# Second cross attention: queries turned and multiplied around the second half of the weighted rows

### Which function is being tuned?

```python
def _L1_xattn_ref(hidden_states, encoder_hidden_states, Wq, Wk, Wv, Wo, gq, gk):
    ...
    q = (hidden_states @ Wq).reshape(B, Sq, H, D)
    k = (encoder_hidden_states @ Wk).reshape(B, Skv, H, D)
    v = (encoder_hidden_states @ Wv).reshape(B, Skv, H, D)
    q = rmsnorm(q, gq)
    k = rmsnorm(k, gk)
    scores = jnp.einsum('bqhd,bkhd->bhqk', q, k) * scale
    attn = jax.nn.softmax(scores, axis=-1)
    out = jnp.einsum('bhqk,bkhd->bqhd', attn, v)
    out = out.reshape(B, Sq, H * D)
    return out @ Wo
...
x = x + _L1_xattn_ref(_layernorm(x, axis=-1), ctx_1024, L1_xattn_Wq, L1_xattn_Wk, L1_xattn_Wv, L1_xattn_Wo, L1_xattn_gq, L1_xattn_gk)
```

### Which lines change?

In steps that have no key banks (all of the last sequence, heads 13 to 15 of the others, and all heads but head 1 of the first two sequences, 61 steps in all) TensorE turns the queries between the two halves of the weighted rows and multiplies them right after the second half, ahead of pair 6 and of the query bank. ScalarE's copies of the two follow its copies of pairs 4 and 5, ahead of that of pair 6. Where such a step has no query bank either, the maxima are turned in the next step, after the first pair of scores and the turned weighted rows.

```diff
@@ -2180,6 +2180,15 @@
             return [x for x in out if x[0] == "S"] if h < H - 1 else []
         return [x for x in out if x[0] == "S" or (x[0] == "K" and h < KT and not early(b)) or (x[0] == "Q" and h in QSTEP)]
 
+    def short(b, h, more):
+
+
+        return (early(b) or not more or h >= KT) and not (h == 1 and more)
+
+    def late_max(b, h, more):
+
+        return short(b, h, more) and "Q" not in order(b, h, more)
+
     def fills_before(b):
 
         return NQU + PAIRS + b * (FILLS - NKU) if early(b) else b * FILLS + (NQU + PAIRS - EARLY * NKU)
@@ -2535,20 +2544,22 @@
                         unit_squares("K0")
                         exponentials(1)
                         scores(4, 5)
+                        if short(b, h, more):
+                            if more or h < H - 2:
+                                columns(qT[:, :], pQ[:, 0, :], q_event(b, h, "T", more), gg[:, 0:1])
+                                columns(qe[:, sp_, :], pQ[:, 1, :], q_event(b, h, "E", more))
+                            scores(6)
+                            queries(h)
+                            continue
                         unit_squares("K1")
                         scores(6)
                         if h == 1 and more:
                             columns(xnT[:, :, :], pQ[:, :, :], q_event(b, h, "X", more))
-                        if more or h < H - 2:
-                            columns(qT[:, :], pQ[:, 0, :], q_event(b, h, "T", more), gg[:, 0:1])
+                        columns(qT[:, :], pQ[:, 0, :], q_event(b, h, "T", more), gg[:, 0:1])
                         unit_squares("K2")
-                        if h >= KT:
-                            queries(h)
-                        if more or h < H - 2:
-                            columns(qe[:, sp_, :], pQ[:, 1, :], q_event(b, h, "E", more))
+                        columns(qe[:, sp_, :], pQ[:, 1, :], q_event(b, h, "E", more))
                         unit_squares("K3")
-                        if h < KT:
-                            queries(h)
+                        queries(h)
                     if not more:
                         columns(pe_c[:, :], pQ[:, 0, :], q_event(b, H - 1, "P", more) + 1)
 
@@ -2684,6 +2695,8 @@
                             for t in range(TB):
                                 last = pe.transpose(pQ[:, 0, t * P:t * P + P], pe_q[:, t, :], k.ident[:, :])
                             last.then_inc(q_filled, 1)
+                        if h and late_max(b, h - 1, more):
+                            max_T(n)
                         pair(1)
                         pe.wait_ge(mdiag_ready, n + 1)
                         pe.matmul(pM[:, 1, :], ones_bf[:, :], mdiag[:, :, :], start=True, stop=True).then_inc(shift_psum, 1)
@@ -2697,23 +2710,28 @@
                         weighted(0)
                         if h < KT and more:
                             pair(5)
+                        if short(b, h, more):
+                            if more or h < H - 2:
+                                queries_T(n + 2, sp_, q_event(b, h, "T", more))
+                            weighted(1)
+                            if more or h < H - 2:
+                                queries_e((h + 2) % H, q_event(b, h, "E", more))
+                            pair(6)
+                            queries(h)
+                            if ahead and not late_max(b, h, more):
+                                max_T(n + 1)
+                            continue
                         keys("K1")
                         weighted(1)
                         pair(6)
                         if h == 1 and more:
                             x_columns(b + 1, q_event(b, h, "X", more))
-                        if more or h < H - 2:
-                            queries_T(n + 2, sp_, q_event(b, h, "T", more))
+                        queries_T(n + 2, sp_, q_event(b, h, "T", more))
                         keys("K2")
-                        if h >= KT:
-                            queries(h)
-                        if more or h < H - 2:
-                            queries_e((h + 2) % H, q_event(b, h, "E", more))
+                        queries_e((h + 2) % H, q_event(b, h, "E", more))
                         keys("K3")
-                        if h < KT:
-                            queries(h)
-                        if ahead:
-                            max_T(n + 1)
+                        queries(h)
+                        max_T(n + 1)
                     if not more:
                         n, event = b * H + H, q_event(b, H - 1, "P", more) + 1
                         pe.wait_ge(pe_ready, n)
```

### What did one profiled run look like?

The page is one execution under the profiler, slowest core; times in us unless marked ns, Lnnn a source line. Parts: engine busy times, 40 slices in busy tenths (PEclk is TensorE's granted clock), DMA queues, the critical chain, the costliest instruction groups (busy, mean ns, idle before and its releaser), DMA issues. The chain is left out here.

```text
span 4605.9 us, 77430 instructions
## 1 busy us (share of the span) xinstructions
PE 4071.2 (88%) x26947; PEld 2892.1 (63%) x26947; DVE 2931.9 (64%) x5335; ACT 2627.2 (57%) x5477; POOL 1155.4 (25%) x783
## 2 busy tenths in 40 slices
PE   7749999999976699567999999999999999999798
PEld 4435555555534486224777777777778777788644
DVE  4457777777745324775666666666666667666575
ACT  4427777777764424434666666666666666666200
POOL 0035655556513403571000012111111112100000
PEclk9959999999998899768999999999999999999799
DMA  0000000000003387200000000000000000000000
GB/s 25 21 8 8 9 9 9 9 9 9 2 18 148 109 268 262 69 0 15 1 15 1 8 8 1 15 1 16 1 1 15 1 15 1 1 1 1 8 0 18
DMA packets 89089, 130.80 MB, mean 28 GB/s; under 512 B 11848, under 2 KB 77680, under 8 KB 87408
## 3 DMA queue, kind: packets, MB, share of 16 engines
q1 hardware_dynamic: 79536, 101.13, 6.9%
q0 software_dynamic: 9216, 25.18, 1.7%
HBM read 93.24 MB, written 33.03 MB: 27 GB/s over the span
## 5 line engine op out<-in xcount | busy, mean ns | idle before, releaser
L2600 PE MATMUL xb_pS<-xb_qe,xbw_eT 128*128 128x256 f32 x3328 | 845.9, 384 | 35.0 <-ACT xb_qe L2454 29.4
L2668 PEld LDWEIGHTS xb_pV<-xb_eK,xb_sc 128*128 128x128 f32 x6656 | 777.2, 192 | 57.0 <-issue 31.1
L2668 PE MATMUL xb_pV<-xb_eK,xb_sc 128*128 128x129 f32 x6656 | 783.2, 276 | 8.3 <-ACT xb_sc L2525 4.6
L2475 ACT ACTIVATE xb_sc<-xb_pS,xbw_rk 128x256 f32<-128x256 f32 x1536 | 639.1, 472 | 217.8 <-PE xb_pS L2600 200.7
L2600 PEld LDWEIGHTS xb_pS<-xb_qe,xbw_eT 128*128 128x128 f32 x3328 | 589.5, 192 | 143.7 <-issue 39.8
L2421 DVE TENSOR_TENSOR xb_sc<-xb_sc,xb_pM 128x1664 f32<-128x1664 f32 x256 | 471.7, 1884 | 125.7 <-PE xb_pM L2689 124.7
L1077 ACT ACTIVATE xa_probs<-xa_pS 128x512 f32<-128x512 f32 x832 | 453.4, 598 | 71.9 <-PE xa_pS L1201 54.7
L2525 ACT ACTIVATE xb_sc<-xb_sc 128x1664 f32<-128x1664 f32 x256 | 407.3, 1591 | 30.0 <-DVE xb_sc L2421 30.0
L2363 DVE TENSOR_TENSOR xb_most<-xb_most,xb_sc 128x768 f32<-128x768 f32 x256 | 244.8, 956 | 209.7 <-ACT xb_sc L2475 207.3
L842 DVE TENSOR_REDUCE xa_mpart<-xa_pA 128x1 f32<-128x1024 f32 x256 | 313.3, 1224 | 99.2 <-PE xa_pA L1174 96.4
L1212 PE MATMUL xa_pY<-xa_probs,xa_va 128*32 128x256 f32 x3584 | 282.1, 393 | 0.4 <-ACT xa_probs L1077 0.4
(11 more groups left out here) (495 smaller groups left out, 7109.2 us busy)
## 6 DMA issues: line engine op xcount, KB each, us to landing
exp_wa<-in_moe_w13T SPq DMA_DIRECT2D x64, 352.0 KB, 4.5
expert_in<-route_zeros SPq DMA_DIRECT2D x4, 2048.0 KB, 20.4
exp_xs<-expert_in SPq DMA_DIRECT2D x64, 128.0 KB, 3.6
expert_out<-exp_yo SPq DMA_DIRECT2D x64, 128.0 KB, 3.7
xbw_eT<-in_ctxT SPq DMA_DIRECT2D x8, 800.5 KB, 4.3
xa_eT<-in_ctxT SPq DMA_DIRECT2D x8, 792.5 KB, 4.1
xb_eK<-in_ctx_rows SPq DMA_DIRECT2D x8, 768.0 KB
exp_wb<-in_moe_w2T SPq DMA_DIRECT2D x64, 88.0 KB
```

The costliest lines, as they stand in the source:

```text
L2475: ins = nc.scalar.activation(dst, src, ACT.Copy, scale=r)
L2600: last = pe.matmul(pS[:, at_, (kt % 2) * S:(kt % 2) * S + S], eT[:, epar, kt * P:kt * P + P], qe[:, par, :], start=True, stop=True)
L2668: last = pe.matmul(pV[:, t, 0:HD + 1], sc[:, sp_, kt, t * P:(t + 1) * P], eK[:, par, kt, 0:HD + 1], start=kt == 0, stop=kt == KT - 1)
```

### What were the times without the change?

| what | us |
|---|---|
| median of 3 runs | 4597.4 (4591.84 to 4598.69) |
| the profiled execution's own time | 4607.58 |
| its span in the trace | 4605.9 |
| TensorE matmul busy in the span | 4071.2 (88%) |
| VectorE busy | 2931.9 (64%) |
| ScalarE busy | 2627.2 (57%) |
| TensorE busy, 2200 to 2300 us (sequence 0) | 92.53 of 100 |
| TensorE busy, 2700 to 2800 us (a sequence with key banks) | 100.00 of 100 |
| TensorE busy, 4140 to 4200 us (last sequence) | 55.46 of 60 |

### Faster or slower?

Change in run time: -1.1%.

The changed kernel takes 4546.94 us (median of 4 runs, 4543.31 to 4548.77) against 4595.09 us (4 runs, 4591.84 to 4598.69): ratio 0.9893, 95% interval 0.988 to 0.9905, 48 us less.

A forecast was written before the change was run, and what follows sets the result against it. The prediction took TensorE to set the pace of the second cross attention. Gains of 18 us (no query bank), 10 us (heads 4 to 12) and 8 us (heads 13 to 15) made about 36 us, giving 4561 us, range 4550 to 4580.

The forecast's parts named there:

- Turning the queries under the weighted rows takes the 0.80 us wait away: Before L2595, TensorE's 0.80 us idle for the turned queries' copy vanishes, as 26 products (about 3 us) still run.
- Steps without a query bank gain 0.65 us each, 18 us: In 28 steps without a query bank, TensorE's idle of 1.13 us becomes 0.5: 0.65 us each, 18 us.
- 1.17 us from the product to the next scores: Time from L2595 to the next scores in the last sequence; L2595 and pair 6 were to fill about 0.9.
- The two new waits: Steps without a query bank: TensorE waits 0.25 us before the next scores and another 0.25 for the maxima.
- an idle time of 1.13 us: TensorE's idle per head before the change: 0.80 us before L2595 and 0.33 before the next scores.
- such a restart: Roughly 0.1 us of TensorE restart, said to vanish together with the 0.80 us wait before L2595.
- Steps with a query bank, heads 4 to 12, gain 0.9 to 1.0, 10 us: Ten steps of the first two sequences: the bank covers both new waits, 0.9 to 1.0 us each, 10 us.
- Heads 13 to 15 gain 0.4 us each, 8 us: In 21 steps the bank already covers the first wait; only the second goes, some 0.4 us each, 8 us.
- The chain from pair 6 over the maxima to the shift, pushed behind the product, might hold the weighted rows back, 4614 us: Strongest contrary case: weighted rows held back a net 1.2 us in 29 steps, losing 35 us against 18 won: 4614 us.
- The chances (0.91 for faster): Whole kernel: faster by over 0.2% 0.91, within 0.2% 0.06, slower by over 0.2% 0.03.

### Why was the prediction right in direction and too small?

The main cause of the measured 48 us: TensorE, which sets the pace of the second cross attention, no longer waits for ScalarE's copy of the turned queries, and waits far less for ScalarE's copy of their product. The idle time that the traces put down to the two copies summed to 62.1 us before and to 1.8 us after. Some 0.3 us a step is left for the product in the 28 steps without a query bank (a bank is the next sequence's queries), inside a row of matmuls where no list names it: about 9 us, an estimate. Waits for the maxima rose from 4.6 to 9.0 us. The steps became 50.5 us shorter in the two profiled executions.

**Turning the queries under the weighted rows takes the 0.80 us wait away: right.** The copy of the turned queries now runs while 26 products (3.07 us) go on, and the product starts with nothing idle ahead of it. The 26 products ahead of the turning took 3.06 us and the 26 behind it 3.07, so the turning in their midst cost only its own 0.2 us.

**Steps without a query bank gain 0.65 us each, 18 us: right in mechanism, 0.1 too small.** They gained 0.75 (15.08 to 14.33, 15.49 to 14.74), 20.7 us in 28 steps. The forecast read 1.17 us from the product to the next scores. That held: from the first weights of the product to those of the next scores it was 1.17 before (4152.55 to 4153.72) and is 1.17 now (4106.71 to 4107.88). The two new waits, forecast at 0.25 each, are about 0.3 before the next scores and 0.19 before the maxima, 0.5 as forecast, and the shift waits another 0.07. What came out too small is what they were set against, an idle time of 1.13 us. Matmuls that began after a wait also ran 0.10 us longer than the same ones without a wait, at both places (0.70 against 0.60 us for two, 1.13 against 1.03 for four). The forecast named such a restart and then left it out of its sum. With it: 1.13 + 0.20 - 0.50 - 0.07 = 0.76 us.

**Steps with a query bank, heads 4 to 12, gain 0.9 to 1.0, 10 us: right.** They gained 1.02 to 1.04, 10.3 us.

**Heads 13 to 15 gain 0.4 us each, 8 us: this is the step that failed.** They gained 1.0 on average, 21.0 us in 21 steps, and the 13 us between the two are most of the miss. The forecast held that the bank already covered the wait for the turned queries, which the trace confirms, and put the other wait at 0.4 us, near the 0.33 that it had read in the last sequence; it rested on no row of such a head. That wait was 0.98 us. In these heads TensorE ran the bank ahead of the product, and ScalarE, which works through its list in order, copied and squared the bank (0.60 and 0.59 us) before it came to the product. The change puts the copy of the product ahead of both, and on TensorE the product ahead of the last pair of score tiles (pair 6) and of the bank, which then cover the copy.

Two runs take the two parts of this apart. With nothing changed but the order on ScalarE, the step fell from 16.34 to 15.79 us (kernel 4588.45 against 4596.31 us); 0.44 us of the wait stayed, as nothing on TensorE covered the copy. With TensorE's new order and the copy of the product still behind the bank on ScalarE, the step took 16.77 us, 0.43 more than before the change and 1.48 more than with it (kernel 4578.81 against 4546.94 us, the latter from another series). So the gain of 1.05 us does not divide into a share for each engine: ScalarE's order alone gives 0.55, TensorE's alone costs 0.43, and together they give 1.05.

The Trainium skill, page "PSUM — Partial Sum Buffer", section "Engine vs sequencer instructions", says that ScalarE's queue is strictly first in, first out. The trace agrees: the copy that could have begun about 0.64 us after the product, at 2901.05, began only at 2901.58, behind the square that had begun at 2901.10.

**The chain from pair 6 over the maxima to the shift, pushed behind the product, might hold the weighted rows back, 4614 us: this did not happen, but it names the coupling.** TensorE's waits for the exponentials ahead of the weighted rows were 4.6 us in all before and 4.0 after. Turned late without the queries' part, the maxima cost 0.39 us a step and the kernel took 4609.66 us, against 4596.31 for the kernel before in the same series. The queries' part without the late maxima left the steps of the last sequence at 15.18 us, 0.10 above the kernel before (kernel 4569.13 us), since TensorE then stood 1.58 us before the transpose. Together they take 0.75 us off a step. The gain of these 28 steps belongs to neither half: moving the queries ahead of pair 6 delays the maxima, and what fills that delay is the pair and the turned rows that the late transpose lets pass.

**The chances (0.91 for faster) pointed the right way; the range was too narrow below**, as one of three kinds of steps had been priced by likeness to another.

### What carries over to other kernels?

Before pricing a reordering, read one timeline of every kind of step that it touches: the same wait on the same line was 0.33 us in one kind and 0.98 in another, because another engine's list stood in a different order. On an engine that works in order, a short copy on which the pacing engine waits belongs ahead of longer work whose consumer is not yet waiting. When two chains meet in one engine's list, try the moves together as well as apart; here the two halves changed a step by +0.10 and +0.39 us alone and by -0.75 together, and in heads 13 to 15 the orders of the two engines changed it by -0.55 and +0.43 alone and by -1.05 together.

### What did the runs show of the hardware?

One step did not follow from the order of the work. Head 1 of sequence 0 took 16.61 us before and 18.15 after, though its own instructions are not changed. Stretches of the changed kernel (columns: from and to, length, busy time of TensorE, its weight loads, VectorE, ScalarE and GpSimd with their instructions, granted clock, DMA share, GB/s):

```profile
2152.00:2156.00 4.00, 2.37 (x14) 1.47 (x14) 1.88 (x6) 1.91 (x4) 0.00 (x0) 1.00 0.00 0
2156.00:2160.00 4.00, 4.00 (x13) 3.04 (x14) 0.52 (x2) 1.44 (x4) 0.00 (x0) 0.57 0.02 4
2160.00:2164.00 4.00, 3.86 (x20) 3.12 (x19) 4.00 (x4) 3.54 (x7) 0.00 (x0) 1.00 0.00 0
```

The clock fell for some 3 us from its upper level (2.4 GHz) to its lower one (1.2 GHz), right after a stretch in which TensorE waited three times and was busy 2.37 of 4 us. The kernel before has the same stretch in its head 1: from 2167.61 to 2171.61 TensorE was busy the same 2.37 us with the same 14 matmuls, and in the 4 us behind it the clock stayed at 1.00. What TensorE did just before thus does not set the two apart. With ScalarE's order alone changed, the fall came in head 1 of sequence 1 (18.29 us, clock 0.67 from 2423 to 2427) and not in sequence 0; with the copy of the product last it came where it does in the changed kernel (18.15 us); in the two runs on the late maxima it did not come there at all. It costs 1.5 to 1.7 us, and why it comes in one program and not in another stays open.
